# Experts on blocks of tokens sorted by expert, with indirect transfers and weights chosen by a register

**Profile.** One profiled execution on the slowest core, in us unless ns is written; L12 is line 12 of the kernel. 1 busy time (PEld: TensorE's weight loads), 2 busy tenths in 40 slices (PEclk: granted clock), 3 DMA queues, 4 the chain that ended last, 5 costly groups with the idle time before them and its releaser, 6 DMA issues.

```text
span 997.6 us, 22773 instructions
## 1 busy us (share of the span) xinstructions
PE 877.3 (88%) x9249; PEld 539.9 (54%) x9368; DVE 555.8 (56%) x1533; ACT 465.5 (47%) x842; POOL 171.2 (17%) x327
## 2 busy tenths in 40 slices
PE   3489689799989999899999999889998999989787
PEld 1135366466554666556554656647455556646554
DVE  4372346665684445664686355664768264665344
ACT  1235277454336377543425567644415647745221
POOL 3000255001000164100000145300100035400000
PEclk9799699999999999999999999989999999999799
DMA  7400010000400020000400011000310011000000
GB/s 263 142 2 16 8 41 3 2 2 17 50 1 2 1 66 9 3 2 2 64 1 2 2 48 26 3 2 2 44 22 2 2 31 32 3 2 2 1 0 11
DMA packets 22743, 23.30 MB, mean 23 GB/s; under 512 B 5232, under 2 KB 21488, under 8 KB 22128
## 3 DMA queue, kind: packets, MB, share of 16 engines
q1 hardware_dynamic: 20192, 19.42, 8.6%
q10 hardware_dynamic: 2448, 2.43, 0.8%
HBM read 9.26 MB, written 1.05 MB: 10 GB/s over the span
## 4 chain that ended last, share of the span: by engine, by line
PE 69%; DVE 13%; ACT 6%; issue 5%; POOL 4%; DMA 2%; ACTq 1%; SPq 0%; DVEq 0%; POOLq 0%
PE psum L1645 11%; PE psum L1555 8%; PE psum L1521 6%; DVE maxima L1254 6%; PE psum L1540 5%; PE psum L1788 5%; PE psum L1658 4%; PE psum L1855 3%; PE psum L1594 3%; PE psum L1524 3%; PE psum L1822 2%; PE psum L1796 2%; PE psum L1543 2%; DVE wide L1352 2%; PE psum L1585 2%
## 5 line engine op out<-in xcount | busy, mean ns | idle before, releaser
L1254 DVE TENSOR_REDUCE maxima<-psum 128x1 f32<-128x128 f32 (+3 forms) x512 | 229.7, 484 | 93.3 <-PE psum L1524 92.2
L916 ACT ACTIVATE probs<-psum 128x1024 f32<-128x1024 f32 (+3 forms) x256 | 173.6, 705 | 175.2 <-PE psum L1543 174.0
L1521 PE MATMUL psum<-ks,qs 128*128 128x512 bf16 (+3 forms) x465 | 131.6, 303 | 33.4 <-DVE maxima L1254 15.7
L1645 PE MATMUL psum<-hT,w_w 128*128 128x512 f32 x256 | 125.0, 612 | 3.8 <-DVE wide L1352 3.4
L1524 PE MATMUL psum<-hidden,ident_b 128*128 128x128 bf16 x512 | 109.5, 223 | 15.1 <-DVE maxima L1254 8.7
L1521 PEld LDWEIGHTS psum<-ks,qs 128*128 128x128 bf16 x512 | 49.7, 98 | 126.6 <-DVE maxima L1254 81.5
L1540 PE MATMUL psum<-qs,ks 128*128 128x256 bf16 (+3 forms) x488 | 106.7, 300 | 11.6 <-DVE maxima L1254 5.2
L1555 PE MATMUL psum<-probs,v_aug 128*12 128x512 f32 (+3 forms) x1024 | 94.8, 443 | 0.0
L757 POOL TENSOR_TENSOR var_eps<-mv,w_eps 128x4 f32<-128x4 f32 x8 | 1.6, 202 | 470.5 <-DVE mv L1196 470.5
L1074 ACT ACTIVATE a_bd<-sT 32x256 f32<-32x256 f32 x192 | 78.8, 410 | 2.3
L1658 PEld LDWEIGHTS psum<-w_w,wide 128*128 128x128 f32 x512 | 64.2, 192 | 23.9 <-issue 19.3
(11 more groups left out here) (153 smaller groups left out, 1245.0 us busy)
## 6 DMA issues: line engine op xcount, KB each, us to landing
w_w<-in_w SPq DMA_DIRECT2D x3, 1024.0 KB, 8.6
qs<-parts SPq DMA_DIRECT2D x48, 64.0 KB
ks<-parts SPq DMA_DIRECT2D x36, 64.0 KB
w_qkv<-in_qkv SPq DMA_DIRECT2D x1, 1536.0 KB, 6.8
qs<-parts SPq DMA_DIRECT2D x48, 32.0 KB
ks<-parts SPq DMA_DIRECT2D x48, 32.0 KB
x_sb<-in_x SPq DMA_DIRECT2D x4, 256.0 KB, 3.0
qs<-m_hi SPq DMA_DIRECT2D x64, 2.0 KB
```

Of the source, the lines that this page charges most:

```text
L916: act.activation(probs[:, n % P_RING, :, 0:width], psum[:, k:k + R, 0:width], ACT.Exp, scale=(1.0 / HD0, 1.0 / HD1 ** 0.5)[a])\
L1254: dve.tensor_reduce(maxima[:, g % 2, at:at + 1], s, AX.X, ALU.max)\
L1521: pe.matmul(psum[:, k, 0:(t + 1) * P], qs[:, C * r + c, t * P:(t + 1) * P], ks[:, c, 0:(t + 1) * P], start=True, stop=True)
L1645: ins = pe.matmul(psum[:, k + i, :], w[("w1", "w3")[i]][:, e, fc * P:(fc + 1) * P], hT[:, :], start=True, stop=True)
```

**Starting point.**

| | before |
|---|---|
| median of 3 runs | 999.6 us (996.03 to 999.95) |
| profiled execution: time, span | 999.46 us, 997.6 us |
| TensorE matmul busy | 877.3 us (88%) |
| TensorE weight load busy | 539.9 us (54%) |
| VectorE busy | 555.8 us (56%) |
| ScalarE busy | 465.5 us (47%) |
| GpSimd busy | 171.2 us (17%) |
| chain that ended last | PE 69%, DVE 13%, ACT 6%, issue 5%, POOL 4%, DMA 2% |
| mean granted clock of TensorE | 0.969 of full speed |

**Computes.**

```python
t = _rmsnorm(x, g2).reshape(-1, D)
probs = jax.nn.softmax(t @ router_w, axis=-1)
vals, idx = jax.lax.top_k(probs, K)                 # K = 2 of E = 8
w = vals / jnp.sum(vals, axis=-1, keepdims=True)
gate = jnp.sum(jax.nn.one_hot(idx, E, dtype=t.dtype) * w[..., None], axis=1)
hid = jax.nn.silu(jnp.einsum('td,edf->tef', t, w1)) * jnp.einsum('td,edf->tef', t, w3)   # F = 256
y_e = jnp.einsum('tef,efd->ted', hid, w2)
y = jnp.einsum('ted,te->td', y_e, gate)
return res + y.reshape(b, s, D)
```

**Patch.** For every batch but the last, the experts no longer take all tokens. After the router, VectorE works out a slot for each of the 1,024 pairs of token and chosen expert, so that each expert's tokens fill whole blocks of 128 slots, at most 15 blocks in all; TensorE helps with one small product (`rank`) that counts with a triangle of ones. GpSimd scatters the normalised tokens by 8 indirect transfers to `by_slot` in DRAM, and SyncE loads them back sorted, in 4 quads of up to 4 blocks. For each block TensorE loads the owner's number into a register, transposes the block, forms two hidden products of 256 columns with the weights that the register chooses, transposes the hidden block twice, and forms two output products of 128 columns. ScalarE takes all transposes and outputs out of PSUM. Each quad's outputs go to `y_slot` in DRAM; during the hierarchical attention GpSimd gathers them by 8 indirect transfers in token order, and VectorE adds the two shares of each token. Quad 0 stands between the maxima (from the 20th on), quads 1 to 3 stand after attention 0. K's split is moved ahead in `junction`, K's 12 stacking transfers go to ScalarE's queue in every batch, and the load of the next x and the store of the output come later in `rest`. The last batch keeps the dense experts.

```diff
+    def output(q):
+        return [("output", q, k) for k in range(len(blocks_of(q)))]
+    def turn(q):
+        return [("turn", q)]
+    def flip(q, h):
+        return [("flip", q, h)]
     places = {
-        "start0": hidden(0, 0), "start1": hidden(0, 1),
-        "gate": hidden(1, 0) + output(0) + hidden(1, 1),
-        "ffn": output(1) + hidden(2, 0) + hidden(2, 1) + both(3),
+        "out0": turn(1) + hidden(1, 0), "norm1": hidden(1, 1) + flip(1, 0), "rms1": flip(1, 1) + turn(2) + output(1),
+        "xn1T": hidden(2, 0) + hidden(2, 1), "hT": flip(2, 0) + turn(3) + flip(2, 1), "c": output(2) + hidden(3, 1),
+        "v1": hidden(3, 0) + flip(3, 1) + flip(3, 0) + output(3),
     }
-    pieces = both(4) + both(5)
-    assert 2 * len(pieces) <= AHEAD[0]
-    for k, piece in enumerate(pieces):
-        places["max", 2 * k + 1] = [piece]
-    places.update({
-        "out0": hidden(6, 0) + output(5, (0, 1)), "norm1": hidden(6, 1), "rms1": output(5, (2, 3)),
-        "xn1T": hidden(7, 0) + output(6, (0, 1)), "hT": output(6, (2, 3)), "c": hidden(7, 1), "v1": output(7),
-    })
...
+    steps = {0: turn(0), 6: flip(0, 0), 9: flip(0, 1), 11: output(0)}
+    for k, piece in enumerate(hidden(0, 0) + hidden(0, 1)):
+        steps[1 + k + k // 2] = [piece]
+    places.update({("max", QUAD_AT + n): pieces for n, pieces in steps.items()})
     return places
-BESIDE = beside_places()
-EXPERT_ORDER = [item for place, items in BESIDE.items() if place not in ("start0", "start1") for item in items]
+QUAD_AT = 20
+BESIDE = quad_places()
...
+        returned = wide[:, 6:8, :].rearrange("p a n -> p (a n)").rearrange("p (k t d) -> p k t d", k=2, t=T)
+        by_slot = nc.dram_tensor("by_slot", (BLOCKS * P, D), F32, kind="Internal").ap()
+        y_slot = nc.dram_tensor("y_slot", (BLOCKS * P, D), F32, kind="Internal").ap()
...
-                    maxima_rows(b, a, g)
+                stack(b, a, between)
+            def load_sorted(b):
+                sp.wait_ge(*nth(scatter_in, b, 16 * 2 * T))
+                for q in range(QUADS):
+                    n = len(blocks_of(q))
+                    sp.dma_start(sorted_h[q].rearrange("p (j d) -> p j d", d=D),
+                                 by_slot[4 * P * q:4 * P * q + n * P, :].rearrange("(j p) d -> p j d", p=P))\
+                        .then_inc(sorted_in[q][0], 16)
+            def store_quad(b, q):
+                sp.wait_ge(*drain(b, "ey", q))
+                n = len(blocks_of(q))
+                sp.dma_start(y_slot[4 * P * q:4 * P * q + n * P, :].rearrange("(j p) d -> p j d", p=P),
+                             sorted_h[q].rearrange("p (j d) -> p j d", d=D)).then_inc(y_out[q][0], 16)
             def store(b, last_expert):
...
                 if moe:
-                    store(moe, drain(moe, "ey", EXPERTS - 1))
-                stacks(b, 1)
-            def rest(b, after):
+                    load_sorted(moe)
+                else:
+                    sp.dma_start(by_slot[:, :].rearrange("(j p) d -> p j d", p=P),
+                                 zeros[:, 0:2 * D].bitcast(F32).unsqueeze(1).to_broadcast([P, BLOCKS, D]))\
+                        .then_inc(zero_in[0], 16)
+                for g in range(G):
+                    maxima_rows(b, 0, g)
+                if moe:
+                    store_quad(moe, 0)
+                def quads():
+                    for q in range(1, QUADS if moe else 0):
+                        store_quad(moe, q)
+                stacks(b, 1, quads)
+            def rest(b, after, moe):
+                maxima_rows(b, 1, 0)
+                if moe:
+                    store(moe, nth(summed, moe, 2 * T))
+                maxima_rows(b, 1, 1)
                 if after:
                     sp.wait_ge(*nth(base_done, b, 1))
                     load_x(after)
-                rows(b, 1)
+                maxima_rows(b, 1, 2)
...
             pool.memset(hidden[:, :, :], 0.0).then_inc(setup_pool[0], 1)
-            pool.wait_ge(setup_pool[0], 5)
+            pool.memset(sorter[:, :, :], 1.0).then_inc(setup_pool[0], 1)
+            pool.wait_ge(setup_pool[0], 6)
+            pool.affine_select(out=sorter[:, 0, :], in_=sorter[:, 0, :], compare_op=ALU.is_ge, fill=0.0,
+                               base=-1, pattern=[[1, P]], channel_multiplier=-1).then_inc(setup_pool[0], 1)
...
+                        if u == 1:
+                            for q in range(QUADS):
+                                pool.wait_ge(*nth(y_out[q], moe, 16))
+                        pool.indirect_dma_start(
+                            out=returned[:, k, t, :], out_offset=None, in_=y_slot[:, :],
+                            in_offset=bass.IndirectOffsetOnAxis(ap=slot[:, k, t:t + 1], axis=0))\
+                            .then_inc(back_in[t][0], 16)
+                base()
                 if after:
                     norm0(after)
...
+                if after:
+                    pool.wait_ge(*nth(slot_done, b, SLOT_READY))
+                    pool.wait_ge(zero_in[0], 16)
+                    for k in range(2):
+                        for t in range(T):
+                            pool.indirect_dma_start(
+                                out=by_slot[:, :], out_offset=bass.IndirectOffsetOnAxis(ap=slot[:, k, t:t + 1], axis=0),
+                                in_=ao[:, t, :], in_offset=None).then_inc(scatter_in[0], 16)
             batches(pool, rest, junction, head, lambda b: None)
...
+                    act.wait_ge(*fill(b, "bT", q))
+                    act.activation(sorted_T[q % 2][:, 0:columns_of(q)], psum[:, bank(b, "bT", q), 0:columns_of(q)],
+                                   ACT.Copy, scale=w["g2"][:, 0:1]).then_inc(*frees(b, "bT", q))
+                    return
+                if kind == "output":
+                    if piece[0] == len(blocks_of(q)) - 1:
+                        act.wait_ge(*fill(b, "ey", q))
+                        act.activation(sorted_h[q], psum[:, bank(b, "ey", q), 0:columns_of(q)], ACT.Copy)\
+                            .then_inc(*frees(b, "ey", q))
+                    return
+                if kind == "flip":
+                    h = piece[0]
+                    n = half_of(q, h)[1]
+                    act.wait_ge(*fill(b, "eT", q, h))
+                    act.activation(wide[:, 2 * (q % 2) + h, 0:n], psum[:, bank(b, "eT", q, h), 0:n], ACT.Copy)\
+                        .then_inc(*frees(b, "eT", q, h))
+                    return
+                h, k = piece
+                if k == 0:
+                    return
+                n = half_of(q, h)[1]
+                act.wait_ge(*fill(b, "ehid", q, h))
+                if q:
+                    act.wait_ge(*drain(b, "ehid", q - 1, h))
+                elif h:
+                    act.wait_ge(*nth(acc_done, b, 1))
+                act.activation(esilu[h][:, 0:n], psum[:, bank(b, "ehid", q, h), 0:n], ACT.Silu)\
                     .then_inc(esilu_done[0], 1)
             def junction(b, after):
...
                 act.activation(v_aug[:, :, :, 0:HD1],
                                psum[:, bank(b, "v1"), 0:T * 64].rearrange("p (t h d) -> p t h d", t=T, h=H),
                                ACT.Copy).then_inc(*frees(b, "v1"))
+                beside(moe, "v1", quad)
                 if moe:
                     table(ACT.Exp)
...
                     if u == UNITS + 1:
                         attention(b, 1, range(IN_FRONT))
...
+        def slots(dve, b):
+            steps = [SLOT_CHOSEN]
+            def link(ins):
+                steps[0] += 1
+                ins.then_inc(slot_done[0], 1)
+                dve.wait_ge(*nth(slot_done, b, steps[0]))
+            k = bank(b, "rank")
+            rank = psum[:, k, 0:T * EXPERTS].rearrange("p (t e) -> p t e", t=T)
+            count = psum[:, k, T * EXPERTS:(T + 1) * EXPERTS]
+            full = w["numbers"][:, 16:20].unsqueeze(1).to_broadcast([P, EXPERTS, 4])
+            before = w["numbers"][:, 20:84].rearrange("p (e o) -> p e o", o=EXPERTS)
+            both = pick[:, :, :, :]
+            dve.wait_ge(*fill(b, "rank"))
+            link(dve.tensor_tensor(fits[:, 0:EXPERTS, 0:4], count.unsqueeze(2).to_broadcast([P, EXPERTS, 4]), full,
+                                   ALU.is_gt))
+            link(dve.tensor_reduce(start_at[:, 0, :], fits[:, 0:EXPERTS, 0:4], AX.X, ALU.add))
+            link(dve.tensor_tensor(fits[:, 0:EXPERTS, :], before,
+                                   start_at[:, 0, :].unsqueeze(1).to_broadcast([P, EXPERTS, EXPERTS]), ALU.mult))
+            link(dve.tensor_reduce(start_at[:, 1, :], fits[:, 0:EXPERTS, :], AX.X, ALU.add))
+            link(dve.scalar_tensor_tensor(
+                out=route[:, 0, :, :], in0=start_at[:, 1, :].unsqueeze(1).to_broadcast([P, T, EXPERTS]),
+                scalar=float(P), in1=rank, op0=ALU.mult, op1=ALU.add))
+            for c in range(2):
+                link(dve.tensor_tensor(pick[:, c, :, :], route[:, 2 + c, :, :], route[:, 0, :, :], ALU.mult))
```

(171 more changed lines are left out.)

162 lines of the change are left out of this document (97 added, 65 removed).

**Forecast.** The prediction took TensorE to bound the kernel where the experts stand. Its terms, -12 + 8 + 3 + 1 + 2 = +2 us a batch, three times +6, gave 1006 us, range 972 to 1034.

**After the run.**

| | before | after |
|---|---|---|
| median | 997.97 us (4 runs, 996.03 to 999.95) | 1077.84 us (4 runs, 1075.13 to 1078.9) |
| ratio to before | | 1.08 (95% interval 1.0769 to 1.0831) |
| span of the profiled execution | 997.6 us | 1076.4 us |
| PE, DVE, ACT, POOL busy | 877.3, 555.8, 465.5, 171.2 us | 878.1, 533.2, 475.8, 219.7 us |
| chain: PE, DVE, ACT, POOL, DMA | 69, 13, 6, 4, 2% | 60, 13, 8, 6, 5% |

The kernel is 8% slower. TensorE has less expert work by the columns of its products, yet is busy as long as before, at a lower granted clock. The table cuts the period of the second batch at TensorE's first record of each kind, in both traces (us).

What follows compares the result with a forecast made beforehand.

Steps and rivals of the forecast that it cites:

- forecast loss of 2 us a batch: Whole batch: -12 + 8 + 3 + 1 + 2 = +2 us, three times +6, giving 1006 us.
- a saving of 12 us: Ahead of attention 0: experts 0 to 5 (30 us) go, quad 0 (7 us) comes; the stretch saves 12 us.
- Behind attention 0 TensorE is full, so 8 us of work and 3 us of an uncovered chain are added: Behind attention 0: 12 us of experts give way to 20 us of blocks, +8 us; last quad's uncovered chain, +3 us.
- The full row: Profile row behind attention 0 in the kernel before: TensorE busy 20.06 of 20.1 us, read as TensorE bounding it.
- The maxima start 11 us earlier: Ahead of attention 0: with experts 0 to 5 gone, the maxima were estimated to start 11 us earlier.
- The stretch of maxima with quad 0: Maxima ahead of attention 0, VectorE busy 16.69 of 18.3 us; quad 0 adds 7 us; forecast gain about 1 us.
- Register loads and addresses cost 1 us: Experts' products on TensorE: register loads and computed addresses of 60 products add perhaps 1 us a batch.
- The rest costs 2 us more: In the rest, GpSimd already busy 31.28 of 61.6 us: 8 gathers, 8 additions and store waits cost perhaps 2 us.
- The alternative named as strongest, 976 us: Ahead of attention 0 most of 23 us comes back, last quad's tail covered: -8 us a batch; faster had chance 0.38.

**Why the prediction was wrong.**

The forecast was 1006 us, in a range of 972 to 1034; measured were 1077.84 us against 997.97 us. The direction, slower, came out, but a forecast of 0.6% with a chance of 0.48 for slower and 0.38 for faster hardly names one. The forecast loss of 2 us a batch was 26 us on average. In the second batch it stands as follows: ahead of attention 0 a saving of 12 us was forecast and 1.1 us were lost; behind attention 0 a loss of 8 + 3 us was forecast, and 1 us for the registers, and 20.3 us were lost; in the hierarchical attention 2 us were forecast and 5.6 us lost; attention 0 itself, not in the sum, took 1.1 us more, which was not taken apart.

**The main cause: the experts moved from places where they cost next to nothing to a place where they cost 18 to 20 us a batch.** The sorted form needs less of TensorE, but three of its four quads (groups of up to 4 blocks of 128 slots) stand behind attention 0. With the pieces of these three quads left out the kernel took 1022.8 us, so they cost 55 of the 80 us. The stretch that they stand in grew from 18.3 to 38.6 us. Where each block's expert was made a constant, it took 32.1 us at a full granted clock. The 20.3 us then divide as follows, by TensorE's time:

- 7.1 us are more work: TensorE busy 25.34 us against 18.26 us before.
- 6.7 us are waits, nearly all for the quad's own results: 32.1 us less 25.34 us busy, where it was idle for 0.04 us before. Between a quad's hidden products and its outputs stand a silu on ScalarE, a multiply on VectorE, a turn on TensorE and a copy on ScalarE, and TensorE waits for the multiply and for the copy.
- 5.8 us are TensorE at the lower of its two rates: 31.16 us busy at a clock of 0.83 against 25.34 us at 1.00.
- The remaining 0.7 us is further idle time.

Register loads are no item of their own here: in the kernel after they seem to be covered by the slow products. Where the clock held and the registers were kept (the kernel without scatters and gathers), 1.5 us of idle time came up ahead of quad 2's products, so a full clock alone would have given back about 3.5 us and not 5.8 (an estimate).

With the same pieces in an order that puts the next quad's products ahead of a quad's turns the kernel took 1058.99 us, 19 us less, and the stretch 31.7 us. So order alone takes away a third of the 20.3 us, and by the division above waits and low clock, not the amount of work, were the larger part.

**"Behind attention 0 TensorE is full, so 8 us of work and 3 us of an uncovered chain are added": 20.3 us were added.** This step fails in its waits and in the clock. The work was well sized (8 forecast, 7.1 measured). The 3 us for the last quad's chain were met as well: TensorE waits 2.8 us at quad 3. But it waits another 3.7 us at quad 1 and 0.9 us at quad 2, and neither these nor the low clock had a term in the sum. The full row was read rightly for the kernel before, whose chain of waits runs through TensorE's products there. What it doesn't tell is how long the stretch is without them: with no expert work in it, it took 18.9 us, as two norms pass between VectorE and GpSimd. The 12 us of experts 6 and 7 had filled a latency, at full clock. A row in which an engine is full tells that adding work costs time, not that removing work gives it back.

**"The maxima start 11 us earlier": they start 1.8 us earlier.** With the maxima themselves, the saving of 12 us ahead of attention 0 that did not come is the term that missed by most, by 13 of the 26 us. K's transfers were named, with 7.75 us of issue, but their landing was given no time. The first of the 24 stacking transfers is issued 7.9 us behind the first projection, the last lands 25.3 us later, and K's last takes 12.27 us from issue to landing. In the kernel before these transfers had ended only about 3 us ahead of the first maximum, so no more could be saved there while they started when they did. Making experts 0 to 3 smaller in the kernel before, by about 13 us of TensorE a batch at full clock (an estimate), moved the first maximum by 1.4 to 5.7 us and the whole kernel from 997.41 to 990.86 us. So the experts ahead of the maxima, too, had been nearly free, and in the kernel after what took their place is TensorE idle at a clock of 0.64.

**The stretch of maxima with quad 0: forecast to gain about 1 us, it lost 2.9 us.** With constant experts it took 20.4 instead of 24.2 us. The gap ahead of quad 0's first product was 2.04 us with the register loads and 0.55 us without; the rest of that difference goes with products at the lower rate (1.52 us against 1.10 us for the same four records).

**"Register loads and addresses cost 1 us": with constants in their place the kernel took 1056.48 us, 7 us less a batch.** The loads cost 1.5 us ahead of quad 0, and about as much again ahead of quad 2 once the clock holds; the forecast of 1 us was too low. Addresses don't stretch the products (16 records in 3.72 and 3.69 us). The rest goes with the clock behind attention 0, which was 1.00 in two of three batches with constants and 0.83 or 0.84 in all three of the kernel after, beside equal waits. Registers alone don't make it fall behind quad 1's wait: with registers but without scatters and gathers it held there, and the stretch had 0.92 to 0.94. Why it holds in one kernel and not in the other is not settled.

**"The rest costs 2 us more": it cost 5.6 us.** GpSimd's busy time there rose from 31.28 to 38.23 us. Without indirect transfers 1.7 us of the 5.6 came back; the other 3.9 us, in which the additions, the waits for stores and a later start of GpSimd's sums may each have a part, were not taken apart.

The alternative named as strongest, 976 us, needed the stretches ahead of attention 0 to give back most of the 23 us of work taken out there. They gave back nothing: -1.8 us up to the maxima and +2.9 us in them.

The Trainium skill, "TensorE: Matmul & The Clock Gate", in its section "HAM oscillation — how this bites in real kernels", tells of a kernel in which waits of about 3 to 5 us for a transfer, between groups of products, make the gate fall back, so that each next group starts at the lower rate. The trace agrees in part, and with shorter waits: behind the 1.94 us wait of quad 1, 16 output records take 3.75 us in the kernel after, but 2.02 us behind the same wait without scatters and gathers and 2.05 us with constant experts. The same page, in "Part 1: The HAM clock gate (the "warmup" mystery)", says that the point at which a kernel's first products reach the higher rate differs from run to run. That doesn't explain the constant experts: the mean clock was 0.935 to 0.938 in all four of their executions and 0.922 to 0.926 in all four of the kernel after.

**What to carry to other kernels.**

Work that fills the wait for a transfer or for another engine's latency can be nearly free, and saving it then gains next to nothing: before counting a saving, ask how long the stretch would be with that work gone (here 18.9 us against 18.3 us with it), and when the transfers beside it end (here about 3 us ahead of the first maximum). When work is replaced by a form with less work but more hand-overs between engines, count the hand-overs of every piece, and place the next piece's independent products into each of them; that order alone was worth 19 of 80 us. Allow for TensorE's products behind such waits at the lower rate: 25.3 us of products became 31.2 us.

**What the runs showed of the hardware.**

- The 24 stacking transfers of 64 KB took 25.8, 19 and 25.4 us from the first issue to the last landing in three batches of one kernel (the one with smaller experts 0 to 3), all on SyncE's queue. They took 25.3 us with K's half on ScalarE's queue and scatters beside them. Whether the second queue gains anything is not separated from the scatters. With the sorted loads in the scatters' place K's last landed 14.72 us after its issue instead of 12.27 us.
- A scatter of 128 rows held GpSimd for 0.96 us, 1.27 us from one to the next, and took a median of 6.0 us from issue to landing; a gather took a median of 2.5 us.
- Loading the four register values of a quad on TensorE's queue left it idle for 2.04 us where 0.55 us were left without them, and for 1.49 us ahead of quad 2's products where nothing slower covered it. A moving operand chosen by a register streamed as fast as a fixed one (16 records in 3.72 and 3.69 us).
- The same wait of 1.94 or 1.95 us was followed by 16 output records in 3.75 us in one kernel and in 2.02 or 2.05 us in two others. The length of the wait alone did not decide the clock.
